# A state-space scan beside a mixture of experts: the first state's decay in two PSUM banks, and another order of the two scans

### What does this kernel compute?

```python
dt = softplus(x_conv @ W_dt + b_dt)
A = -exp(A_log)                                # 256 x 16
def step(h, inp):                              # for each token in turn
    xt, dtt, Bt, Ct = inp
    dA = exp(dtt[:, :, None] * A)              # the decay
    h = h * dA + (dtt * xt)[:, :, None] * Bt[:, None, :]   # + the inflow
    y = einsum('bdn,bn->bd', h, Ct) + xt * D
    return (h, y)
```

### What does the change do?

- `decay0`, the decay of the turn's first state, lies in two PSUM banks, one for each half of the channels. The second state's decay stays in one SBUF row.
- VectorE scans the second state first (joined in the first half of a sequence, as before), then the first state, always in two instructions of 512.
- VectorE's order in a turn is now: scans, statistics, times C of the first state, normalisation, times C of the second state.
- The bank of `decay0[1]` is also that in which TensorE spreads C for the second state. So C is spread there after the first state's scan, and ScalarE makes `decay0[1]` of the next turn only after times C of the second state.
- The projections of the five tasks go to `psT`, the bank of the expert's transposes, in place of a bank of their own; TensorE waits for the turn's gelu before a task and for the task's result to be taken before the next transposes.
- GpSimd makes the second state's inflow as soon as that scan is done, then waits for the expert output, then makes the first state's.
- Some once-per-chunk work moves: copy of the sum after the root, seed after the down product, the convolution one turn earlier, the tasks' turns.

```diff
-TASKS = [None, "gate0", None, "dt0", "dt1", None, "gate1", None]
+TASKS = [None, "gate0", "bc", "dt0", "dt1", "gate1", None, None]
...
-        decay_row, inflow_row, h_row = (scan_area.take(n, JOIN + 1) for n in (2, 2, 4))
+        decay_row, inflow_row, h_row = (scan_area.take(n, JOIN + 1) for n in (1, 2, 4))
...
-        psC = pb("psC", [P, 2 * CHUNK])
-        psB = pb("psB", [P, CHUNK])
+        psD = pb("psD", [P, 3 * CHUNK])
...
+        bank = [psD[:, i * CHUNK:(i + 1) * CHUNK] for i in range(3)]
+        decay0, C_rep = bank[0:2], [bank[2], bank[1]]
...
@@ GpSimd, a turn
-                        y_at_hand(c * PAIRS + pr - 1)
-                        inflow_of(s + 2, (pr * 2 + 2) % STATE, 0, c + 1, chunk)
-                        inflow_of(s + 3, (pr * 2 + 3) % STATE, 1, c + 1, chunk)
+                        inflow_of(u + 1, (pr * 2 + 3) % STATE, 1, c + 1, chunk)
+                        y_at_hand(u - 1)
+                        inflow_of(u + 1, (pr * 2 + 2) % STATE, 0, c + 1, chunk)
@@ ScalarE
+            def decay0_of(v, hd, n, par):
+                if hd == 0:
+                    act.wait_ge(S["scan0_done"], v + 1)
+                else:
+                    act.wait_ge(S["hC1_done"], v + 1)
+                nc.scalar.activation(decay0[hd], dt_sb[par][:, hd], ACT.Exp, scale=A_sb[:, hd, n:n + 1]
+                                     ).then_inc(S["exp0_done"], 1)
...
+                        decay1_of(u + 1, state[1], g, par)
+                        decay0_of(u + 1, 0, state[0], par)
+                        hidden_root(u)
                         if pr == 0:
                             copy_sum(c)
-                        decay_of(s + 2, state[0], 0, g, par)
-                        decay_of(s + 3, state[1], 1, g, par)
-                        hidden_root(u)
+                        elif TASKS[pr - 1] is not None:
+                            take(TASKS[pr - 1], g, ahead)
                         copy_xT(u + 1)
+                        decay0_of(u + 1, 1, state[0], par)
...
                         with_gelu()
                         copy_y(u, (pr - LAG) % RING, pr % 2, e_y)
                         gelu(u, pr % 2, e)
@@ TensorE
+            def spread_C1(v, n, par):
+                pe.wait_ge(S["scan0_done"], v + 1 + 1)
+                nc.tensor.matmul(C_rep[1], pick[:, n, :], bc_parts[par], start=True, stop=True).then_inc(S["repC1_ready"], 1)
...
+                        if pr > 0 and TASKS[pr - 1] is not None:
+                            wait_taken(TASKS[pr - 1], g)
                         transpose_h(u)
                         up(u + 1, e_up)
...
+                        spread_C0(u + 1, state[0], par, g)
+                        if pr == 0:
+                            project_out(c)
+                        transpose_x(u + 2)
                         if TASKS[pr] is not None:
+                            pe.wait_ge(S["gelu_done"], u + 1 + 1)
                             task(TASKS[pr], g)
...
                         if pr == PAIRS - 1:
                             transpose_sum(c + 1)
                         down(u - 1, (pr + 1) % 2, e_down)
+                        spread_C1(u + 1, state[1], par)
+                        if pr == 0:
+                            seed(c)
                         if pr != PAIRS - 1:
                             add_up(u, pr % 2)
@@ VectorE, a turn
-                            scan_of(u, pr * 2, 0, half)
-                            scan_of(u, pr * 2 + 1, 1, half)
+                            scan1_of(u, pr * 2 + 1, half)
+                            scan0_of(u, pr * 2, half)
...
                             times_C(u, pr * 2, 0, half)
+                            hidden_norm(u)
                             times_C(u, pr * 2 + 1, 1, half)
-                            hidden_norm(u)
...
```

More of the change, by code:

```diff
@@ L51 @@
 BC = 2 * STATE
-TASKS = [None, "gate0", None, "dt0", "dt1", None, "gate1", None]
-BC_TURN = 2
-CONV_TURN = 2
+TASKS = [None, "gate0", "bc", "dt0", "dt1", "gate1", None, None]
+BC_TAKEN = TASKS.index("bc") + 1
+CONV_TURN = 1
 GATE_TURN = 6
@@ L245, in build_program @@
         psTr = [psH, psT]
-        ssm_bank = [psC[:, 0:CHUNK], psC[:, CHUNK:], psB[:, :], psC[:, 0:CHUNK]]
+        bank = [psD[:, i * CHUNK:(i + 1) * CHUNK] for i in range(3)]
+        decay0, C_rep = bank[0:2], [bank[2], bank[1]]
+        ssm_bank = [bank[0], bank[1], bank[2], bank[0]]
         names = """gate_zero join_zero w_small w_in w_mamba w_ffn w_end biases_in pads_found pad_fill b_split b_split_out b_rows_in consts_pool zeros_ready
@@ L404, in _ @@
                         u = c * PAIRS + pr
-                        if pr == BC_TURN + 2:
+                        if pr == BC_TAKEN + 1:
                             store_B(c + 1)
@@ L423, in _ @@
             sp.wait_ge(S["mo_stored"], 16 * (CHUNKS + 1) + 16)
-            sp.wait_ge(S["exp_done"], CHUNKS * STATE + 2)
+            sp.wait_ge(S["exp0_done"], KD * (MAMBA_TURNS + 1))
+            sp.wait_ge(S["exp1_done"], MAMBA_TURNS + 1)
             sp.wait_ge(S["dbx_done"], CHUNKS * STATE + 2 + 2)
@@ L525, in _, with inflow_of @@
                 pool.memset(v[:, :, CHUNK:CHUNK + 1], 0.0).then_inc(S["join_zero"], 1)
-            def inflow_of(s, n, k, g, chunk):
+            def inflow_of(v, n, k, g, chunk):
                 par = n // 2 % 2
                 pool.wait_ge(S[f"B_loaded{par}"], 16 * (chunk * (PAIRS // 2) + n // 4 + 1))
-                pool.wait_ge(S["scan_done"], s + 2 - k)
-                if n == 0:
+                pool.wait_ge(S[f"scan{k}_done"], v + 1)
+                if n == 1:
                     pool.wait_ge(S["dtx_ready"], g + 1)
@@ L534, in inflow_of @@
                                    ALU.mult).then_inc(S["dbx_done"], 1)
-            for k in range(2):
-                inflow_of(k, k, k, 0, 0)
+            for k in (1, 0):
+                inflow_of(0, k, k, 0, 0)
             with pool.Fori(0, BATCH) as b:
@@ L555, in _ @@
             pool.wait_ge(S["xT_loaded"], 16 * (CHUNKS + 2))
-            pool.wait_ge(S["exp_done"], CHUNKS * STATE + 2)
+            pool.wait_ge(S["exp0_done"], KD * (MAMBA_TURNS + 1))
+            pool.wait_ge(S["exp1_done"], MAMBA_TURNS + 1)
             pool.wait_ge(S["dbx_done"], CHUNKS * STATE + 2 + 2)
@@ L636, in _, with decay1_of @@
             act.sem_inc(S["y_copied"], 1)
-            def decay_of(s, n, k, g, par):
-                if n == 0:
+            def decay0_of(v, hd, n, par):
[5 more added lines that the diff above has]
+                                     ).then_inc(S["exp0_done"], 1)
+            def decay1_of(v, n, g, par):
+                if n == 1:
                     act.wait_ge(S["dtx_ready"], g + 1)
-                act.wait_ge(S["scan_done"], s + 1)
+                act.wait_ge(S["scan1_done"], v + 1)
                 for hd in range(KD):
-                    e = nc.scalar.activation(decay[:, k, hd], dt_sb[par][:, hd], ACT.Exp, scale=A_sb[:, hd, n:n + 1])
-                e.then_inc(S["exp_done"], 1)
+                    e = nc.scalar.activation(decay[:, 0, hd], dt_sb[par][:, hd], ACT.Exp, scale=A_sb[:, hd, n:n + 1])
+                e.then_inc(S["exp1_done"], 1)
             def copy_xT(t):
@@ L692, in take @@
                     act.wait_ge(S["gate_ready"], 2 * g + hd + 1)
-                    nc.scalar.activation(gate_silu[par][:, hd], psB[:, :], ACT.Identity, bias=b_in_sb[:, KD + hd:KD + hd + 1]
+                    nc.scalar.activation(gate_silu[par][:, hd], psT[:, :], ACT.Identity, bias=b_in_sb[:, KD + hd:KD + hd + 1]
                                          ).then_inc(S["gate_raw"], 1)
@@ L698, in take @@
                     act.wait_ge(S["bc_ready"], g + 1)
-                    nc.scalar.activation(bc_f, psB[0:PARTS * BC, :], ACT.Identity, bias=b_bc_sb[:, 0:1])
-                    nc.scalar.activation(bc_parts[par], psB[0:PARTS * BC, :], ACT.Identity, bias=b_bc_sb[:, 0:1]
+                    nc.scalar.activation(bc_f, psT[0:PARTS * BC, :], ACT.Identity, bias=b_bc_sb[:, 0:1])
+                    nc.scalar.activation(bc_parts[par], psT[0:PARTS * BC, :], ACT.Identity, bias=b_bc_sb[:, 0:1]
                                          ).then_inc(S["bc_taken"], 1)
@@ L703, in take @@
                     act.wait_ge(S["dt_ready"], 2 * g + hd + 1)
-                    nc.scalar.activation(mid[:, hd], psB[:, :], ACT.Abs, bias=b_dt_sb[:, hd:hd + 1])
-                    nc.scalar.activation(dt_sb[par][:, hd], psB[:, :], ACT.Relu, bias=b_dt_sb[:, hd:hd + 1]
+                    nc.scalar.activation(mid[:, hd], psT[:, :], ACT.Abs, bias=b_dt_sb[:, hd:hd + 1])
+                    nc.scalar.activation(dt_sb[par][:, hd], psT[:, :], ACT.Relu, bias=b_dt_sb[:, hd:hd + 1]
                                          ).then_inc(S["soft_taken"], 1)
@@ L752, in _ @@
             act.sem_inc(S["gate_done"], 1)
-            for k in range(2):
-                decay_of(k, k, k, 0, 0)
+            decay1_of(0, 1, 0, 0)
+            decay0_of(0, 0, 0, 0)
```

(90 more changed lines are left out.)

11 lines of the change are left out of this document (3 added, 8 removed).

### Where does the old version spend its time?

One profiled execution on the slowest core, in us unless ns is written; L12 is line 12 of the kernel. 1 busy time (PEld: TensorE's weight loads), 2 busy tenths in 40 slices (PEclk: granted clock), 3 DMA queues, 4 the chain that ended last, 5 costly groups with the idle time before them and its releaser, 6 DMA issues.

```text
span 1951.8 us, 30963 instructions
## 1 busy us (share of the span) xinstructions
PE 1589.5 (81%) x6910; PEld 979.4 (50%) x6911; DVE 1641.8 (84%) x2482; ACT 1450.5 (74%) x2519; POOL 1079.9 (55%) x563
## 2 busy tenths in 40 slices
PE   5888388879797888789888887887988797876799
PEld 4564154545555555545554554554555455543344
DVE  4766499979997999799979998999899899951797
ACT  3554278887886989687968796987788778866576
POOL 2777657565755656475647565656566657632000
PEclk9777699989998999899988999999999899989799
DMA  7996633333342333234332332333333233332884
GB/s 243 353 359 251 231 89 85 94 78 89 76 104 68 98 83 99 76 78 104 88 87 73 94 95 72 94 97 83 85 81 91 76 89 76 91 69 38 277 270 152
DMA packets 182642, 235.90 MB, mean 121 GB/s; under 512 B 45351, under 2 KB 148135, under 8 KB 182458
## 3 DMA queue, kind: packets, MB, share of 16 engines
q1 hardware_dynamic: 140828, 172.35, 28.6%
q0 software_dynamic: 26160, 36.06, 10.4%
q10 hardware_dynamic: 15472, 25.33, 3.6%
HBM read 149.98 MB, written 83.70 MB: 120 GB/s over the span
## 4 chain that ended last, share of the span: by engine, by line
PE 33%; DVE 30%; issue 17%; ACT 14%; POOL 2%; ACTq 2%; DVEq 1%; DMA 1%; SPq 0%; POOLq 0%
DVE area L1251 8%; DVE area L1247 7%; PE psH L936 5%; ACT area L644 5%; DVE h_norm L1281 3%; PE psY L1019 3%; PE psX L946 3%; PE psY L964 3%; DVE area L1268 2%; PE psT L926 2%; PE psC L892 2%; PE psY L1109 2%; DVE hstats L1273 2%; PE psB L991 2%; PE psY L975 2%
## 5 line engine op out<-in xcount | busy, mean ns | idle before, releaser
L533 POOL TENSOR_TENSOR area<-area,more 128x1024 f32<-128x1024 f32 x258 | 610.1, 2383 | 566.1 <-DVE area L1247 214.2
L511 POOL DMA_INDIRECT expert_d<-y_out,meta x139 | 326.0, 2345 | 74.4 <-ACT y_out L660 48.7
L644 ACT ACTIVATE area<-area,A_sb 128x512 f32<-128x512 f32 x516 | 335.8, 713 | 41.1 <-DVE area L1247 16.2
L1247 DVE TENSOR_TENSOR_SCAN area<-area 128x1025 f32<-128x1025 f32 x128 | 308.9, 2455 | 34.4 <-POOL area L533 28.8
L1251 DVE TENSOR_TENSOR_SCAN area<-area,h_last 128x512 f32<-128x512 f32 x256 | 325.8, 1333 | 4.0 <-PE psY L964 3.8
L936 PE MATMUL psH<-w_sb,ffn_xT 128*128 x544 | 305.3, 691 | 0.6 <-ACT ffn_xT L654 0.6
L1268 DVE TENSOR_TENSOR area<-area,psC 128x1024 f32<-128x1024 f32 x256 | 299.9, 1214 | 4.4 <-PE psC L955 4.4
L946 PE MATMUL psX<-w_sb,h_T 128*128 x1088 | 267.2, 390 | 0.8 <-ACT y_out L660 0.8
L926 PE MATMUL psT<-ident,h_norm 128*128 128x128 f32 x540 | 95.7, 305 | 199.3 <-DVE h_norm L1281 157.3
L678 ACT ACTIVATE h_T<-psT,be_T,g_T 128x128 f32<-128x128 f32 x540 | 203.0, 459 | 70.7 <-PE psT L926 70.7
L964 PE MATMUL psY<-ident,area 128*128 128x128 f32 x2048 | 252.2, 276 | 0.0
(11 more groups left out here) (179 smaller groups left out, 2333.7 us busy)
## 6 DMA issues: line engine op xcount, KB each, us to landing
more<-B_rows_d SPq DMA_DIRECT2D x130, 512.0 KB, 3.9
xin<-sorted_x SPq DMA_DIRECT2D x137, 128.0 KB, 2.0
more<-ssm_d SPq DMA_DIRECT2D x18, 512.0 KB, 4.1
area<-xnT_d SPq DMA_DIRECT2D x18, 512.0 KB, 3.4
mamba_d<-mo_stage SPq DMA_DIRECT2D x17, 512.0 KB, 2.9
area<-L_attn_x SPq DMA_DIRECT2D x8, 1024.0 KB, 6.8
xnT_d<-w_sb ACTq DMA_DIRECT2D x16, 512.0 KB, 6.9
expert_d<-area ACTq DMA_DIRECT2D x8, 1024.0 KB, 8.6
```

The costliest lines, as they stand in the source:

```text
L511: pool.indirect_dma_start(out=expert_d, out_offset=bass.IndirectOffsetOnAxis(ap=meta_tok[:, slot, :], axis=0), in_=y_out[:, buf, :], in_of ...
L533: pool.tensor_tensor(inflow[:, k], dtx, B_rep[par][:, k].rearrange("p (a t) -> p a t", a=1).to_broadcast([P, KD, CHUNK]), ALU.mult).then_i ...
L644: e = nc.scalar.activation(decay[:, k, hd], dt_sb[par][:, hd], ACT.Exp, scale=A_sb[:, hd, n:n + 1])
L1247: a = V.tensor_tensor_scan(h_row[:, buf, 0:JOIN], decay_row[:, k, 0:JOIN], inflow_row[:, k, 0:JOIN], 0.0, ALU.mult, ALU.add)
```

### How fast was the old version?

| what | value |
|---|---|
| median of three executions | 1959.89 us (1957.47 to 1968.45) |
| the profiled execution | 1953.56 us, span 1951.8 us |
| TensorE busy | 1589.5 us (81% of the span) |
| VectorE busy | 1641.8 us (84%) |
| ScalarE busy | 1450.5 us (74%) |
| GpSimd busy | 1079.9 us (55%) |
| chain that ended last, by engine | PE 33%, DVE 30%, issue 17%, ACT 14% |
| from 460 to 1750 us: statistics of an expert tile | 110, one for each turn, so 11.7 us a turn |
| a turn's small ScalarE steps (timeline, 944 to 958 us) | hln 0.28, hrs 0.20, y_out 0.47 us |
| the soft exp and ln of dt, once per chunk | 1.06 us each |
| longest VectorE wait of the chunk that begins near 977 us | 4.55 us for TensorE's psH, 3.17 us for psY |

### What was predicted before the run?

It took VectorE and ScalarE to bound the 128 turns of 11.7 us alternately. Added costs of 3 us per chunk, 48 us, less 25 us of saved contention gave +23 us: 1983 us, range 1915 to 2035.

### What happened to the run time?

Change in run time: +4.4%.

The changed kernel takes 2042.88 us (median of ten, 2038.85 to 2051.15) against 1957.93 us for the kernel before on the same chip (ten). The ratio is 1.0443, with a 95% interval of 1.0411 to 1.0475: 85 us slower.

The account below looks back on a forecast made before the run.

Parts of the forecast that it names:

- the loop: In each turn, decays, root, normalisation, second state's times C, last decay, gelu and table loads form a circle of 9.6 us.
- 3 us more per chunk, 48 us: Summed price of all that the change adds in each chunk, before 25 us of saved contention is taken off.
- short turns of 8.5 us: VectorE's short turns, claimed unable to recur once ScalarE's last decay waits for the second state's times C.
- turns in which ScalarE is full: Turns where ScalarE has no slack, claimed to lengthen by 0.5 to 1.7 us.
- 0.2 us in 64 turns: Cost on VectorE of the first state's scan losing its joined form, put at 15 us in all.
- The wait at a chunk's end: Times C waits some 4 us behind sum transposes, down product and spread, about what the chunk's start lost before.
- Less 25 us of contention really saved: VectorE's scans, stretched while GpSimd multiplies, give back 25 us, out of at most 45 us.
- The scan with its decay in PSUM isn't stretched: First state's scan on VectorE, expected to keep its time beside GpSimd, like the product with C in PSUM holding 1214 ns.
- The other side: If VectorE bounds most turns, 45 us and the earlier inflow come off, seed's wait hidden: 1915 us; chance of faster 0.36.

### Why was the prediction right in its direction and wrong in its size?

The forecast was 1983 us, 23 us slower, with a range of 1915 to 2035 us; the kernel took 2042.88 us, 85 us slower than before and 8 us outside the range.

The main cause is the loop that the shared PSUM bank closes in every turn. The decay of the first state's second half lies in the bank in which C for the second state is spread, so ScalarE may make it only after VectorE's times C, which follows the normalisation, which follows ScalarE's own root. The change puts that decay ahead of the gelu's table load, so gelu, the table load back and the next turn's decays and root all stand behind it. With that one instruction moved behind the gelu, banks and waits kept, the kernel took 1956.48 us, 86 us less and level with the kernel before (ratio 1.000, 0.9971 to 1.0028); VectorE's wait for the root fell from 115.3 to 15.1 us.

The step of the prediction that failed is its price for what the change adds, "3 us more per chunk, 48 us". With that decay moved and C of the second state spread earlier at a chunk's end, the kernel took 1926.03 us: the two waits together cost 117 us, 7.3 us per chunk.

Point by point:

- **The loop exists and takes 9.6 us: right.** The prediction added up the circle of decays, root, normalisation, times C, last decay, table load, y copy, gelu and table load back from rows of before, 9.6 us; the trace of after shows 9.56 us from root to root, and 9.56 us as the shortest turn. The "short turns of 8.5 us" that it says can't recur do not stand in the trace of before, whose shortest step between normalisations is 9.09 us.
- **The price, 3 us per chunk in all: the step that failed.** A chunk became 5.5 us longer on average (98.9 against 93.4 us), with all that VectorE saved already in it. The loop alone was worth 86 / 16 = 5.4 us per chunk. The prediction let turns in which ScalarE is full lengthen by 0.5 to 1.7 us; behind the softplus of dt VectorE waits 3.0 us for the root, 47.6 of the 115.3 us, and in the step to the last turn of a chunk times C waits 1.4 to 2.9 us for its spread, 29.9 us in all, which the prediction does not have: there a projection moved into the bank of the transposes waits for the gelu and stands ahead of the spread. That step rose by 1.8 us, and fell by 2.4 us once the decay had moved. That the first state's halves are no longer scanned by one joined instruction, put at 0.2 us in 64 turns (12.8 us by these factors, not the 15 it says), was cheap: two split scans take 2.39 us, the second state's joined one 2.32 us on average.
- **The wait at a chunk's end is about what the chunk's start lost before: right in every second chunk only.** The prediction expected times C to wait some 4 us for a spread that stands behind the transposes of the chunk's sum; it waits 5.1 us on average (81.9 us in 16 chunks). The eight chunks that begin a sequence had lost 53.1 us at their start before, and lose 51.6 us now. The eight others had lost 4.4 us and lose 41.8 us now. With the spread ahead of the transposes, the kernel took 1993.14 us, 50 us less.
- **"Less 25 us of contention really saved": right on VectorE, but not in the time of this kernel.** Its busy time fell by 85 us, 25 us of it in the scans (634.7 to 609.4 us) and most of the rest in the small products of B, C and dt, which had been stretched to 1752 to 2060 ns and take 682 to 1219 ns now. But those microseconds became waiting: VectorE's idle time rose from 310 to 483 us. Only with both waits out of the way is the kernel 32 us faster than before. How the 3 us per chunk are made up is not written out, so whether they already held part of this saving stays open. Without the 25 us taken off, the forecast was 1959.89 + 48 = 2008 us, still 35 us short.
- **The scan with its decay in PSUM isn't stretched: right.** It took 1197 to 1257 ns. With the decay back in SBUF and all else kept, the same scans took 2120 to 2154 ns on average, GpSimd's product 2845 in place of 2353 ns, and the kernel 2177.51 us, 135 us more (one run). In this order PSUM is a need, since GpSimd now multiplies beside that scan.
- **The other side, 1915 us if the wait is hidden and VectorE sets the turns: nearly what two moved instructions gave.** With the decay and the spread both moved, the kernel took 1926.03 us, 1.6% faster than before (ratio 0.9837, 0.9786 to 0.9888). The two savings overlap: 50 and 86 us make 117 us together. The scan's wait for the last decay is 105.8 us with the decay alone moved and 148.6 us with both.

So the change holds a real gain on VectorE and loses it twice: to the loop, 86 us by itself, and to the spread at the chunk's end, 50 us by itself. What was not tried is a layout in which that decay and C do not share a bank (the kernel with the decay back in SBUF keeps the wait for times C), so how much of the remaining wait the bank itself costs stays open. Of the 32 us of net gain it was not shown how much is due to the PSUM banks and how much to the new order.

### What carries over to other kernels?

When a buffer is moved to a place that it has to share, follow the new wait around the whole turn: if an engine's instruction now depends on a result that itself depends on that engine's earlier instruction of the same turn, add up the circle, and compare it with the turn. Busy time that is saved on an engine counts only while that engine sets the turn; once a circle sets it, the saving turns into idle time. An instruction that must wait late for its input belongs behind work of its engine that is ready, even if its own reader then waits a little. When a new wait is set against an old one, see first in how many of the repetitions the old one stood.

### What did the runs show of the hardware that was not expected?

After a wait of 6.20 us TensorE's next products ran at half the clock. At the end of a chunk in the kernel after, TensorE waits 6.20 us for the copy of the sum (start, us, line, operation, idle before):

```profile
1035.69 1.97 PE L998 MATMUL psY<-ident,mo_stage 128*128 128x128 f32 x8 [6.20 <-ACT mo_stage L733]
1037.45 3.62 PE L956 MATMUL psX<-w_sb,h_T 128*128 x8
```

By stretches of that kernel (us, busy time of each engine with instructions, TensorE's granted clock, DMA share, GB/s):

```profile
1025.00:1029.00 4.00, 4.00 (x24) 2.53 (x23) 0.85 (x2) 3.51 (x7) 0.00 (x0) 1.00 0.55 123
1029.00:1035.60 6.60, 0.49 (x4) 0.17 (x2) 6.52 (x9) 5.03 (x8) 4.63 (x2) 0.69 0.09 22
1035.60:1037.40 1.80, 1.71 (x8) 1.72 (x9) 0.49 (x1) 0.03 (x1) 1.59 (x2) 0.50 0.32 82
1037.40:1041.00 3.60, 3.60 (x10) 2.41 (x9) 0.00 (x0) 0.00 (x0) 0.00 (x0) 0.50 0.67 146
```

The granted clock was 1.00 (2.4 GHz) while TensorE was busy, 0.69 on average over the wait, and 0.50 (1.2 GHz) for the transposes and the down product behind it, which took 3.62 us; eight matmuls of the same kind took 1.89 us at 1116.60 us of that trace, at a granted clock of 1.00. The spread on which VectorE waits stands right behind them, so by an estimate from these two durations the wait lengthens itself by 1.7 us there.

The conflict of VectorE and GpSimd shows in whole instructions. In the kernel with the first state's decay back in SBUF its scans are not a little slower throughout: at least half are undisturbed (median 1259 ns) and the disturbed ones take up to 3325 ns.
